# Dispatch of a two-block mixture-of-experts kernel: rows scattered to DRAM buckets, four rows gathered per index, weights applied at eviction

## Chip, cores and metric

One core of one Trainium2 chip runs the whole program in one launch. The metric is the device time of one execution in microseconds (us). TensorE is called PE here (PEld its weight loads), VectorE DVE, ScalarE ACT, GpSimd POOL, SyncE SP.

## What is computed

4096 rows (8 x 512) of 128 numbers pass through four residual blocks. The reference, cut to what matters:

```python
x = x + attn_a(layernorm(x))      # "block 1": cumulative products of cosines, two layernorms, a ReLU MLP 16 -> 512 -> 128
x = x + moe(layernorm(x))         # run 0
x = x + attn_b(layernorm(x))      # linear attention with cos/sin features, 16 heads of 8
x = x + moe(layernorm(x))         # run 1, the same weights

def moe(x):                       # E = 8 experts, TOP_K = 2, N = 4096 rows
    logits = xf @ Wr.T
    topk_vals, topk_idx = top_k(logits, 2)
    w = softmax(topk_vals)
    sort_idx = argsort(topk_idx.reshape(-1))          # stable; 8192 choices in the order of their expert
    rev = sort_idx // 2
    sw = w.reshape(-1)[sort_idx]
    chunks = xf[rev].reshape(8, 1024, 128)            # equal chunks of positions, whatever the counts
    h = gelu(einsum('ecd,edf->ecf', chunks, W1))      # 128 -> 512
    eo = einsum('ecf,efd->ecd', h, W2).reshape(8192, 128)
    return zeros.at[rev].add(eo * sw[:, None])
```

Every choice (a row and one of its two experts) thus has a position from 0 to 8191, and position blocks of 1024 are computed with one expert's weights each. A chunk border need not be where one expert's choices end.

## The kernel before

Rows lie 128 to a tile; four tiles are a group (512 rows), so there are 8 groups of rows, and 16 groups of positions. All x stays in SBUF (`x_all`). Each engine has a program of its own, written by hand with semaphores; nothing is reordered, so an instruction that waits holds all that stand behind it on its engine.

**Block 1** runs in pairs of groups (`run_pairs`, a loop in part). A step has the head of pair i+1 (layernorms "x" and "a", angles, cosines), the tail of pair i (MLP, layernorm "s") and the late part of pair i-1 (layernorm "n", router logits). Each layernorm takes its inverse root on POOL (`root`, L496): DVE writes `var`, POOL raises it to -0.5, ACT applies it. ACT writes the normalised rows to `xf`, SP stores them to `xf_dram`.

**Route** (`route`, on DVE from L995) begins when all logits are there: top two of 8 on all 32 tiles at once (`chain` makes each DVE instruction wait for the one before), positions by three matmuls with triangular matrices, then the inverse of the permutation by 64 one-hot matmuls (L1043, L1047 on DVE, L539 on POOL, L1393 on PE). It leaves `gather_all` (which row stands at a position) and `scatter_all`.

**Experts** (`experts`) takes the 16 position groups. For each, POOL gathers 4 x 128 rows from `xf_dram` (`issue_gather`, L527: four indirect DMAs, 128 rows of 512 bytes each); PE transposes them (`turn`), multiplies up (12 matmuls of 512 columns, F), ACT applies Gelu (L697), PE multiplies down (32 matmuls, L1325), DVE copies the result out of PSUM (L1075). For group g the order on PE is up(g), turn(g+1), down(g). In run 0 SP stores the result in order of positions. In run 1 POOL scatters it (`issue_scatter`, L534: four indirect DMAs) to `y_dram`, in the order gather(g+2), scatter(g).

**Attention** (`attention_step`) runs over the 8 groups of rows, 11 steps from b = -1 to 9: head of b+1, features of b, tail of b-1, late part of b-2 (adds the output, layernorm "t", router logits L1235). The head adds run 0's expert output: POOL gathers two choices of each row from `y_dram` (L578: eight indirect DMAs for a group), DVE weights and adds them (L1186, two times four instructions).

**The end**: SP loads `y_dram` group by group, DVE (six groups) and ACT with POOL (two groups) weight and add, SP stores.

Of the kernel before, what the change touches and what calls it, by code (L numbers as in the profile page):

```python
# [28 lines left out]
P = 128  # L29
GT = 4  # L30
# [64 lines left out]
def build(nc, x_in, fw1, fb1, fw2, fb2, gamma1, beta1, gamma2, beta2, wq, wk, wv, wo, rf, wr, ew1, ew2, out):  # L95
# [16 lines left out]
    NHI = NPOS // P  # L112
    HPC = P // M
    NJ = H // HPC
    assert C == P and FC == 4 and EC == 4 and NJ == 4 and BPE == 2 and NI == 4 and NTS == 64 and NQ == 16

    xf_dram = nc.dram_tensor("xf_dram", [NTOK, C], F32).ap()
    y_dram = nc.dram_tensor("y_dram", [NPOS, C], F32).ap()

    def rows(ap, first_tile, tiles=GT):  # L120
        return ap[bass.ds(first_tile * P, tiles * P), :].rearrange("(t p) c -> p t c", p=P)

    with ExitStack() as ctx:
# [12 lines left out]
        after_tri = sb("after_tri", [P, 3 * P], BF16)  # L136
        ones_row = sb("ones_row", [P, P], BF16)
        iota_lo = sb("iota_lo", [P, P], BF16)
        iota_i = sb("iota_i", [P, P], I32)
        pcol_i = sb("pcol_i", [P, 1], I32)  # L140
        pcol = sb("pcol", [P, 1])
# [22 lines left out]
        logits = sb("logits", [P, NE, NT])  # L164
# [6 lines left out]
        def halves(n):  # L171
# [5 lines left out]
            for k in "xasn"}  # L177
# [13 lines left out]
        xf = two("xf", [P, GT, C])  # L191

        gathered, expert_out = yt, rt
# [27 lines left out]

        kfeat = two("kfeat", [P, GT, 2, H * M])
        qfeat = two("qfeat", [P, 2, NJ, GN])
        lo_hot = kfeat[0][:].rearrange("p a b c -> p (a b c)").bitcast(BF16).rearrange("p (s c) -> p s c", c=P)
        hi_hot = qfeat[0][:].rearrange("p a b c -> p (a b c)").bitcast(BF16).rearrange("p (s k c) -> p s k c", k=2, c=NHI)
        hi_one = kfeat[1][:].rearrange("p a b c -> p (a b c)").bitcast(BF16)[:, 0:NTS * NHI].rearrange("p (s c) -> p s c", c=NHI)
        xb_all = kfeat[0][:].rearrange("p a b c -> p (a b c)").rearrange("p (t c) -> p t c", c=C)
# [3 lines left out]
        y_all = [kfeat[q][:].rearrange("p t s (i c) -> p (t s i c)", c=C)  # L231
                 .rearrange("p (s i t c) -> p s i t c", s=SLOTS, t=GT, c=C) for q in range(2)]
# [8 lines left out]
        xft = [pick[:, :, :, :].rearrange("p s e t -> p (s e t)"), rf_block[:, :, :].rearrange("p h m -> p (h m)")]  # L241
# [42 lines left out]
        xf_stored = [sem(f"xf_stored{q}") for q in range(2)]  # L284
        xf_free = [sem(f"xf_free{q}") for q in range(2)]
        xft_psum, xft_ready, logit_psum, logit_ready = sem("xft_psum"), sem("xft_ready"), sem("logit_psum"), sem("logit_ready")

        gap_ready, gap_exp = sem("gap_ready"), sem("gap_exp")
        picked_ready, count_psum, count_ready, pos_psum = sem("picked_ready"), sem("count_psum"), sem("count_ready"), sem("pos_psum")
        hilo_ready, lo_ready, hi_one_ready, hi_row_ready, hi_col_ready = (  # L290
            sem(n) for n in ("hilo_ready", "lo_ready", "hi_one_ready", "hi_row_ready", "hi_col_ready"))
        inv_psum, index_ready = sem("inv_psum"), sem("index_ready")
# [10 lines left out]
        y_gathered = [sem(f"y_gathered{q}") for q in range(2)]  # L303
        out_ready, shared_out_ready, weighted = sem("out_ready"), sem("shared_out_ready"), sem("weighted")
# [5 lines left out]
            "attt_psum", "attt", "wo_psum", "xf", "xft_psum", "xft", "logit_psum", "logit_read", "wo_used")}  # L310
        b_xf_stored = [sem(f"att_xf_stored{q}") for q in range(2)]
        b_xf_free = [sem(f"att_xf_free{q}") for q in range(2)]
        eo_stored = [sem(f"eo_stored{s}") for s in range(2)]

        def run_pipeline(eng, work, steps=None, marks=0):

            work(Batch(0, -1), head=True, feat=False, tail=False, late=False)
            work(Batch(0, 0), head=True, feat=True, tail=False, late=False)
            work(Batch(0, 1), head=True, feat=True, tail=True, late=False)
            with eng.Fori(0, (NG - 4) // 2) as i:  # L320
                if steps:
                    steps.loop(i, marks)
                for off in (2, 3):
                    work(Batch(i, off), head=True, feat=True, tail=True, late=True)
# [1246 lines left out]
```

## Time and profile before

| | us |
|---|---|
| median of 3 runs (808.74 to 813.78) | 809.43 |
| the profiled execution | 810.96 |
| its span | 809.2 |

| Engine | busy us | share of the span |
|---|---|---|
| PE | 527.9 | 65% |
| PEld | 400.2 | 49% |
| DVE | 458.9 | 57% |
| ACT | 347.8 | 43% |
| POOL | 371.1 | 46% |

How to read it: shares over the whole span say little here, because the stages follow one another and each has another limit. The stages by their first instructions: block 1 to about 172 us, route and the first gathers to 219, experts (run 0) to 333, return of its output to 348, attention to 574, route to 617, experts (run 1) to 783, then the final sum and stores. The 256 indirect DMAs that POOL issues (128 gathers L527, 64 scatters L534, 64 gathers L578) are its main work.

### The profile page before, as it was taken

The page shows a single profiled execution, that of the slowest core. Times are in us where ns is not written, and L with a number is a line of the kernel's source. Part 1 is how long each engine was busy: PE and PEld are TensorE (multiplying, and loading weights), DVE is VectorE, ACT ScalarE, POOL GpSimd, SP SyncE. Part 2 cuts the span into 40 slices and gives each one's busy share as a digit, 9 for nine tenths or more (in the row PEclk, how much of TensorE's full clock was granted, in tenths as well). Part 3 has the DMA queues.
Part 4 walks back from the last instruction along what each step waited for, and adds up shares of the span by engine and source line. Part 5 has one row for each costly group of instructions (what it writes and reads, how often), then busy time and mean ns, then how long its engine had stood idle before and what let it go on. Part 6 is the DMA issues. An engine that isn't in the chain of part 4 may idle for free.

```text
span 809.2 us, 10968 instructions
## 1 busy us (share of the span) xinstructions
PE 527.9 (65%) x3517; PEld 400.2 (49%) x3517; DVE 458.9 (57%) x1440; ACT 347.8 (43%) x559; POOL 371.1 (46%) x434
## 2 busy tenths in 40 slices
PE   1065866721499999436789888875144877777730
PEld 1024534521389999424456556543133766666630
DVE  3847888249623434238999999973593222222217
ACT  3125776633033434128788878861121222222212
POOL 3612242215365553275455455110055677777733
PEclk9998767855589999859999999996555999999985
DMA  8000000000024343310011110000001222222129
GB/s 191 9 0 1 27 0 27 26 27 0 19 80 120 105 129 95 93 45 22 24 34 34 36 32 24 14 14 13 13 1 39 68 79 76 77 78 78 53 76 261
DMA packets 55333, 43.31 MB, mean 54 GB/s; under 512 B 6904, under 2 KB 49024, under 8 KB 55296
## 3 DMA queue, kind: packets, MB, share of 16 engines
q1 hardware_dynamic: 47104, 26.06, 11.9%
q0 software_dynamic: 8192, 16.79, 7.5%
q8 instruction: 18, 0.29, 0.2%
q14 instruction: 19, 0.16, 0.1%
HBM read 28.15 MB, written 14.68 MB: 53 GB/s over the span
## 4 chain that ended last, share of the span: by engine, by line
PE 30%; DVE 22%; POOL 17%; issue 15%; ACT 8%; DMA 4%; SPq 2%; DVEq 0%; POOLq 0%; ACTq 0%
PE TB L1325 11%; POOL pair L527 5%; POOL y_dram L534 4%; POOL y_in L578 4%; PE TB L1393 3%; PE F L1316 2%; PE F L1318 2%; PE F L1317 2%; DMA pair<-xf_dram,gather_idx 2%; DVE kfeat L1043 2%; PE TA L1311 2%; SPq L442 1%; ACT sm L644 1%; PE F L1458 1%; DVE pair L1169 1%
## 5 line engine op out<-in xcount | busy, mean ns | idle before, releaser
L697 ACT ACTIVATE hid<-F 128x1024 f32<-128x1024 f32 x64 | 65.6, 1025 | 225.6 <-PE F L1318 225.6
L527 POOL DMA_INDIRECT pair<-xf_dram,gather_idx x128 | 122.6, 958 | 63.8 <-issue 32.0
L1325 PE MATMUL TB<-ew,hid 128*128 128x128 f32 x1024 | 127.0, 285 | 0.0
L1325 PEld LDWEIGHTS TB<-ew,hid 128*128 128x128 f32 x1024 | 125.0, 203 | 0.3 <-ACT hid L697 0.3
L839 DVE CAST xt_part<-TA 128x512 fp32r<-128x512 f32 x32 | 22.1, 691 | 132.5 <-PE TA L1311 132.5
L534 POOL DMA_INDIRECT y_dram<-pair,scatter_idx x64 | 62.6, 978 | 28.6 <-issue 18.6
L578 POOL DMA_INDIRECT y_in<-y_dram,y_idx x64 | 64.8, 1013 | 22.9 <-issue 16.5
L1311 PE MATMUL TA<-ident,pair 128*128 128x128 f32 x128 | 24.4, 323 | 51.5 <-DMA pair<-xf_dram,gather_idx 51.5
L1316 PE MATMUL F<-xt_part,ew_part 128*128 128x512 f32 x128 | 55.1, 430 | 3.0 <-DVE xt_part L840 3.0
L1318 PE MATMUL F<-xt_part,ew_part 128*128 128x512 f32 x128 | 51.9, 406 | 0.0
L1317 PE MATMUL F<-xt_part,ew_part 128*128 128x512 f32 x128 | 51.8, 405 | 0.0
L1311 PEld LDWEIGHTS TA<-ident,pair 128*128 128x128 f32 x128 | 17.8, 165 | 59.7 <-DMA pair<-xf_dram,gather_idx 38.8
L1163 DVE TENSOR_SCALAR pair<-F 128x1024 f32<-128x1024 f32 x32 | 38.9, 1215 | 9.9 <-PE F L1458 8.3
L585 POOL TENSOR_TENSOR rstd_a<-var_a,neg_half 128x4 f32<-128x4 f32 x8 | 8.3, 1032 | 75.5 <-DVE var_a L1150 75.5
L1393 PE MATMUL TB<-qfeat,kfeat 128*128 128x128 bf16 x128 | 21.3, 288 | 28.9 <-DVE kfeat L1047 28.9
L1075 DVE COPY pair<-TB 128x512 f32<-128x512 f32 x32 | 22.0, 687 | 31.1 <-PE TB L1325 31.1
L1169 DVE TENSOR_TENSOR pair<-F,pair 128x1024 f32<-128x1024 f32 x32 | 38.8, 1212 | 0.5
L539 POOL TENSOR_TENSOR qfeat<-kfeat,iota_lo 128x1024 bf16<-128x1024 bf16 x8 | 20.7, 2612 | 38.7 <-DVE kfeat L1043 38.7
L1506 PE MATMUL TA<-kfeat,pair 128*32 128x256 f32 x512 | 29.3, 380 | 11.2 <-ACT kfeat L732 9.7
L1325 PEld LDWEIGHTS TB<-w2t,hid 128*128 128x128 f32 x256 | 32.1, 205 | 4.4 <-issue 4.1
L1325 PE MATMUL TB<-w2t,hid 128*128 128x128 f32 x256 | 32.3, 288 | 0.0
L1393 PEld LDWEIGHTS TB<-qfeat,kfeat 128*128 128x128 bf16 x128 | 13.3, 104 | 37.5 <-DVE kfeat L1047 30.2
(279 smaller groups left out, 1231.5 us busy)
## 6 DMA issues: line engine op xcount, KB each, us to landing
ew<-in_L_ffn_W SPq DMA_DIRECT2D x32, 256.0 KB, 3.9
xf_dram<-xf SPq DMA_DIRECT2D x16, 256.0 KB, 2.3
y_dram<-pair SPq DMA_DIRECT2D x16, 256.0 KB, 2.5
kfeat<-y_dram SPq DMA_DIRECT2D x16, 256.0 KB, 5.2
x_all<-in_L_attn_a_x SPq DMA_DIRECT2D x8, 256.0 KB, 5.0
pair<-xf_dram,gather_idx POOLq DMA_INDIRECT x128, 2.5
out_dram<-x_all SPq DMA_DIRECT2D x8, 256.0 KB, 4.1
y_in<-y_dram,y_idx POOLq DMA_INDIRECT x64, 2.6
```

Source lines behind the costliest of these rows:

```text
L527: g.indirect_dma_start(gathered[s][:, t, :], None, xf_dram[:, :], bass.IndirectOffsetOnAxis(gather_idx[s][:, t:t + 1], 0))\
L534: g.indirect_dma_start(y_dram[:, :], bass.IndirectOffsetOnAxis(scatter_idx[s][:, t:t + 1], 0), expert_out[s][:, t, :], None).then_inc(scat ...
L578: g.indirect_dma_start(y_in[b.q][:, s, t, :], None, y_dram[:, :], bass.IndirectOffsetOnAxis(y_idx[b.q][:, s, t:t + 1], 0)).then_inc(y_gath ...
L697: a(hid[s][:, 2 * half:2 * half + 2, :], F[:, 2 * half:2 * half + 2, :], ACT.Gelu).then_inc(eh_ready, 1)
L1163: return MARK(v.tensor_scalar(dst, src, ROUND, ROUND, ALU.add, ALU.subtract))
L1169: v.tensor_tensor(dst, src, dst, ALU.subtract).then_inc(S["ang"], 1)
L1311: ins = tr(dst[:, t * P:(t + 1) * P], src(t), ident[:, :])
L1316: mm(dst, w[0], x[0], start=True, stop=False)
L1317: mm(dst, w[1], x[0], start=False, stop=False)
L1318: return mm(dst, w[0], x[1], start=False, stop=True)
L1325: ins = mm(dst[:, t * P:(t + 1) * P], hidden(c, t), w(c), start=(t == 0 and c == 0 and not onto), stop=(t == GT - 1 and c == 3))
L1393: ins = mm(TB[1][:, 0:2 * NHI], lo_hot[:, s, :], hi_hot[:, s, :, :].rearrange("p k c -> p (k c)"), start=(s == 0), stop=(s == NTS - 1))
```

## The change

- A row is stored with four more numbers (token number, code of its first expert, gap between its two logits, a zero): 132 numbers, 528 bytes.
- Each expert gets a bucket of 4096 rows in `xs_dram`. The two choices of a row are ranked as soon as its logits are there: `choose` (top two), `rank` (PE, small bf16 matmuls on top of the running `count`), `locate` (slot = bucket start + rank). POOL then scatters the row twice. Block 1 does it by pairs (`send_pair`: 8 indirect DMAs per call, 2 calls per pair), attention by groups (`send_group`: 4 per call, 2 calls). There are 64 such DMAs in each run. `route`, `xf_dram` and its stores are gone.
- When all counts are there, `bucket_starts` and `find_buckets` work out where positions begin. A gather (`issue_gather`) takes **one** index per partition and brings four consecutive rows (528 numbers). Four rows around each bucket's start are first copied to a place of their own (`fix_rows`: one gather, one store), and group 0 is gathered row by row.
- In `experts` the token, code and gap that came along give the scatter index and the weight: sigmoid of the gap by ACT's Tanh (L686), a few small DVE instructions in `give_rows`, and the eviction multiplies by the weight. Both runs now scatter to `y_dram` by token.
- Attention's head therefore loads `y_in` with plain SP DMAs and adds twice; the end loads all groups likewise and DVE alone adds.
- A tile's rows are now taken as (p t) instead of (t p): a partition holds four consecutive rows, in `x_in`, `y_dram` and `out`.
- `run_pairs` and `run_pipeline` are written out, without hardware loops.
- At the start SP clears `xs_dram` (17.3 MB in 16 DMAs, and a small one) from a zeroed SBUF area.

```diff
     def rows(ap, first_tile, tiles=GT):
-        return ap[bass.ds(first_tile * P, tiles * P), :].rearrange("(t p) c -> p t c", p=P)
+        return ap[bass.ds(first_tile * P, tiles * P), :].rearrange("(p t) c -> p t c", t=tiles)
...
+            def send_pair(i, q):
+
+                pool.wait_ge(slots_ready, i + 1)
+                if i == 0:
+                    pool.wait_ge(xs_cleared, 16 * 17)
...
+                for s in range(SLOTS):
+                    for t in range(GT):
+                        write_rows(idx, s * 2 * GT + q * GT + t, rows_all[:, i * 2 * GT + q * GT + t, :], xs_written[i % 2])
...
                 if late:
                     root("n", -1)
+                    if i > 1:
+                        send_pair(i - 2, 1)
                 if head:
                     root("a", 1)
                 if tail:
                     root("s", 0)
+                    if late:
+                        send_pair(i - 1, 0)
...
-            run_pairs(pool, first_block, step, A_POOL)
+            run_pairs(pool, first_block)
+            for q in range(2):
+                send_pair(NI - 1, q)
...
-                def issue_gather(s):
+                def issue_gather(s, idx):
                     pool.sem_inc(pool_held, 1)
-                    for t in range(GT):
-                        g.indirect_dma_start(gathered[s][:, t, :], None, xf_dram[:, :],
-                                             bass.IndirectOffsetOnAxis(gather_idx[s][:, t:t + 1], 0))\
-                            .then_inc(gathered_in[s], 16)
+                    g.indirect_dma_start(rows_of(s), None, xs_dram[:, :], bass.IndirectOffsetOnAxis(idx, 0)).then_inc(gathered_in[s], 16)
...
                 def work(i, s):
+                    act.wait_ge(meta_ready, nth(i, s, base=run * NB))
+                    act.wait_ge(weight_free, nth(i, s, base=run * NB))
+                    a(half_tanh[s][:, :], meta[s][:, :, GAP - C], ACT.Tanh, scale=0.5).then_inc(tanh_ready, 1)
...
+            def choose(src, nt, row, signal):
+
+                lg, is_t, k_ = src, is_top[:, 0:nt, :], key[:, 0:nt, :]
...
+                    chain(v.tensor_reduce(best, lg, AX.X, ALU.max))
+                    chain(v.tensor_tensor(is_t, lg, tiles(best, nt), ALU.is_equal))
+                    chain(v.tensor_tensor(k_, is_t, bonus_t, ALU.mult))
+                    chain(v.tensor_reduce(code, k_, AX.X, ALU.max))
+                    chain(v.tensor_tensor(pick[:, s, 0:nt, :], k_, tiles(code, nt), ALU.is_equal))
+                    if s == 0:
+                        chain(v.scalar_tensor_tensor(rest[:, 0:nt, :], pick[:, 0, 0:nt, :], -3.0e38, src, ALU.mult, ALU.add))
...
+            def locate(nt, rank, idx, signal):
...
+                chain(v.tensor_tensor(at_slot[:, :, 0:nt, :], pick[:, :, 0:nt, :], pos, ALU.mult))
+                chain(v.tensor_reduce(slot_f[:, :, 0:nt], at_slot[:, :, 0:nt, :], AX.X, ALU.add))
+                v.tensor_copy(idx[:, :, 0:nt], slot_f[:, :, 0:nt]).then_inc(signal, 1)
...
                 def give_rows(i, s, first):
-                    dve.wait_ge(eo_psum, nth(i, s, base=run * NB))
                     if not first:
-                        dve.wait_ge((eo_stored, scattered)[run][s], i * (16, 16 * GT)[run])
-                    if run == 1:
-                        v.tensor_copy(scatter_idx[s][:, :], scatter_all[:, bass.ds(i * (2 * GT) + s * GT, GT)])
-                    v.tensor_copy(expert_out[s][:, :, :].rearrange("p a b -> p (a b)"), TB[s][:, :]).then_inc(eo_ready, 1)
+                        dve.wait_ge(scattered[s], i * (16 * GT) + 16 * GT * (NB // 2) * run)
...
+                    dve.wait_ge(eo_psum, nth(i, s, base=run * NB))
+                    v.tensor_tensor(expert_out[s][:, :, :], TB[s][:, :].rearrange("p (t c) -> p t c", t=GT),
+                                    weight[s][:, :].unsqueeze(2).broadcast_to([P, GT, C]), ALU.mult).then_inc(eo_ready, 1)
...
                 if late:
+                    pe.wait_ge(S["picked"], l_.n())
+                    rank(T_A[:, 0:GT * NE], GT, count[l_.q], S["rank_psum"])
+                if tail:
                     for t in range(GT):
                         ins = mm(T_B[:, t * P:(t + 1) * P], att_t[:, t * P:(t + 1) * P], wot[:, :], start=True, stop=True)
```

How the change moves instructions, first on POOL at the end of block 1. Before, after the layernorm "s" of the last pair, the two roots "n" stand next:

```order
L496 TENSOR_TENSOR rstd_n<-var_n,neg_half 128x4
L497 TENSOR_TENSOR shift_n<-neg_mean_n,rstd_n 128x4
L496 TENSOR_TENSOR rstd_s<-var_s,neg_half 128x4
L497 TENSOR_TENSOR shift_s<-neg_mean_s,rstd_s 128x4
L496 TENSOR_TENSOR rstd_s<-var_s,neg_half 128x4
L497 TENSOR_TENSOR shift_s<-neg_mean_s,rstd_s 128x4
L496 TENSOR_TENSOR rstd_n<-var_n,neg_half 128x4
L497 TENSOR_TENSOR shift_n<-neg_mean_n,rstd_n 128x4
```

At the same place of the change (L507 and L508 are the same two instructions, L488 is a send):

```order
L507 TENSOR_TENSOR rstd_n<-var_n,neg_half 128x4
L508 TENSOR_TENSOR shift_n<-neg_mean_n,rstd_n 128x4
L488 DMA xs_dram<-features,slot_idx 32800x132 x8
L507 TENSOR_TENSOR rstd_s<-var_s,neg_half 128x4
L508 TENSOR_TENSOR shift_s<-neg_mean_s,rstd_s 128x4
L507 TENSOR_TENSOR rstd_s<-var_s,neg_half 128x4
L508 TENSOR_TENSOR shift_s<-neg_mean_s,rstd_s 128x4
L488 DMA xs_dram<-features,slot_idx 32800x132 x8
L507 TENSOR_TENSOR rstd_n<-var_n,neg_half 128x4
L508 TENSOR_TENSOR shift_n<-neg_mean_n,rstd_n 128x4
```

Eight sends came to stand ahead of the roots "s" and eight ahead of the roots "n", as did eight ahead of the roots "x" and eight ahead of the roots "a" of the third step; 24 follow the last roots.

Second, POOL's loop over the experts, in run 1. Before:

```order
L527 DMA pair_0<-xf_dram,gather_idx 128x128 x4
L555 REGISTER_ALU
L534 DMA y_dram<-pair_0,scatter_idx 8192x128 x4
L551 REGISTER_ALU
L527 DMA pair_1<-xf_dram,gather_idx 128x128 x4
```

and of the change, where one gather of 528 numbers per partition stands for four of 128:

```order
L548 DMA pair_0<-xs_dram,gather_idx 128x528
L572 REGISTER_ALU
L553 DMA y_dram<-pair_0,scatter_idx 8192x128 x4
L570 REGISTER_ALU
L548 DMA pair_1<-xs_dram,gather_idx 128x528
```

Eight indirect DMAs per position group became five; in run 0 four (gathers only) became five.

Third, DVE in the middle of an attention step, behind the head's layernorm "h". Before, the logits are copied out of PSUM and the angles of unit 2 follow:

```order
L1150 TENSOR_SCALAR var_x<-mv_x 128x4
L1235 ISA
L1235 COPY logits<-TB 128x4x8
L844 TENSOR_SCALAR pair_0<-pair_0 128x1024
L1163 TENSOR_SCALAR pair_1<-F 128x1024
```

In the change the choice of experts stands between them:

```order
L1264 COPY logit<-TB 128x32
L841 TENSOR_REDUCE top<-logit 128x4
...
L849 TENSOR_TENSOR picked<-pick 128x32
L852 TENSOR_REDUCE tile_count<-picked 128x8
...
L868 TENSOR_TENSOR count<-count,tile_count 128x8
L858 TENSOR_SCALAR row_buf<-place 128x4
L859 TENSOR_TENSOR row_buf<-top 128x4
L825 TENSOR_SCALAR pair_0<-pair_0 128x1024
```

Sixteen small instructions came to stand ahead of the absolute value (L844 before, L825 now) of unit 2's angles; three more (`locate`) stand at the head of each later step.

## Rows read from the trace of the kernel before

**Rows 1.** Busy time by stage: stretch, length, engines busy (count), clock, DMA share, GB/s.

```profile
219.50:333.00 113.50, 111.99 (x768) 101.80 (x768) 39.82 (x73) 41.78 (x39) 56.48 (x60) 0.96 0.36 98
346.00:573.00 227.00, 171.82 (x1374) 112.27 (x1374) 177.19 (x438) 159.27 (x266) 96.45 (x112) 0.92 0.10 27
613.00:783.00 170.00, 124.62 (x768) 110.80 (x768) 42.14 (x90) 41.77 (x39) 121.71 (x127) 0.89 0.23 68
```

**Rows 2.** Timeline of POOL in run 1: start, duration, instruction, idle before.

```profile
691.16 1.00 POOL L534 DMA_INDIRECT y_dram<-pair,scatter_idx  x1 [0.30 <-issue]
...
701.35 1.00 POOL L534 DMA_INDIRECT y_dram<-pair,scatter_idx  x1 [0.30 <-issue]
```

**Rows 3.** The chain in order of time, run 0: the first and last of 16 down products.

```profile
228.24 3.57 PE TB L1325 x32
...
329.44 3.59 PE TB L1325 x32
```

**Rows 4.** Timeline of block 1, end of one step and start of the next.

```profile
108.81 1.29 DVE L951 TENSOR_TENSOR xn<-pair,kfeat 128x512 f32<-128x512 f32 x2
...
115.17 1.01 POOL L496 TENSOR_TENSOR rstd_x<-var_x,neg_half 128x4 f32<-128x4 f32 x1 [8.98 <-DVE var_x L865]
```

**Rows 5.** Timeline of the last pair of block 1, of route, and experts' first transposes.

```profile
158.06 1.01 POOL L496 TENSOR_TENSOR rstd_s<-var_s,neg_half 128x4 f32<-128x4 f32 x1 [12.05 <-DVE var_s L865]
...
166.70 1.01 POOL L496 TENSOR_TENSOR rstd_n<-var_n,neg_half 128x4 f32<-128x4 f32 x1 [6.12 <-DVE var_n L865]
...
176.40 0.21 DVE L940 COPY logits<-TA 128x32 f32<-128x32 f32 x1 [1.50 <-PE TA L1371]
176.64 0.58 DVE L1011 TENSOR_REDUCE top<-logits 128x32 f32<-128x256 f32 x1
177.26 0.43 DVE L1012 TENSOR_TENSOR eq<-logits,top 128x256 f32<-128x256 f32 x1
...
210.62 0.22 DVE L1051 SCALAR_TENSOR_TENSOR row_f<-at_pos 128x64 f32<-128x64 f32 x1
...
219.46 1.08 PE L1311 MATMUL TA<-ident,pair 128*128 128x128 f32 x4 [9.21 <-DMA pair<-xf_dram,gather_idx]
```

**Rows 6.** Timeline of attention: two steps, and a slow gather of the POOL queue.

```profile
429.69 0.88 DVE L1194 TENSOR_TENSOR x_all<-x_all,TB 128x128 f32 x4 [0.72 <-PE TB L1538]
...
435.16 1.13 DVE L1186 SCALAR_TENSOR_TENSOR ct<-y_in,w_stage,x_all 128x128 f32<-128x128 f32 x4
...
453.34 0.88 DVE L1194 TENSOR_TENSOR x_all<-x_all,TB 128x128 f32 x4 [0.73 <-PE TB L1538]
...
461.77 1.77 POOL L578 DMA_INDIRECT y_in<-y_dram,y_idx  x1 [0.30 <-issue]
```

**Rows 7.** Timeline: last logits of attention, and first transposes of run 1.

```profile
573.68 0.21 DVE L1235 COPY logits<-TB 128x32 f32<-128x32 f32 x1 [6.81 <-PE TB L1491]
...
616.57 1.08 PE L1311 MATMUL TA<-ident,pair 128*128 128x128 f32 x4 [9.02 <-DMA pair<-xf_dram,gather_idx]
```

**Rows 8.** Timeline: attention's first sum of expert outputs; the last loads and sums.

```profile
348.40 1.14 DVE L1186 SCALAR_TENSOR_TENSOR ct<-y_in,w_stage,x_all 128x128 f32<-128x128 f32 x4 [12.46 <-DMA y_in<-y_dram,y_idx]
...
783.75 13.04 SPq L442 DMA_DIRECT2D kfeat<-y_dram  x16
...
804.31 2.17 DVE L1118 SCALAR_TENSOR_TENSOR x_all<-kfeat,w_slot,sm 128x128 f32<-128x128 f32 x8
```

**Rows 9.** The page's part 2: GB/s moved, in 40 equal slices of the span.

```profile
GB/s 191 9 0 1 27 0 27 26 27 0 19 80 120 105 129 95 93 45 22 24 34 34 36 32 24 14 14 13 13 1 39 68 79 76 77 78 78 53 76 261
```

**Rows 10.** The page's DMA issues: queue, count, KB each, us from issue to landing.

```profile
ew<-in_L_ffn_W SPq DMA_DIRECT2D x32, 256.0 KB, 3.9
...
pair<-xf_dram,gather_idx POOLq DMA_INDIRECT x128, 2.5
```

**Rows 11.** Timeline of ACT in run 0, from one loop iteration to the next.

```profile
249.20 1.28 ACT L697 ACT_TABLE_LOAD   x1
253.56 1.03 ACT L697 ACTIVATE hid<-F 128x1024 f32<-128x1024 f32 x1 [3.07 <-PE F L1318]
```

More of the change, by code:

```diff
@@ new lines, in build @@
+        gather_all = sb("gather_all", [P, NL], I32)
+        bucket_code = sb("bucket_code", [P, NTS])
+        meta = two("meta", [P, GT, RW - C])
+        in_first = two("in_first", [P, GT])
+        half_sign = two("half_sign", [P, GT])
+        half_tanh = two("half_tanh", [P, GT])
+        signed = two("signed", [P, GT])
+        weight = two("weight", [P, GT])
+        FW = GT * 2 * H * M
+        features = sb("features", [P, 4 * FW])
+        kfeat = [features[:, q * FW:(q + 1) * FW].rearrange("p (t s n) -> p t s n", t=GT, s=2) for q in range(2)]
@@ L309, in build @@
             "proj_psum", "ang", "abs", "feat", "kvt_psum", "kvt", "kv_psum", "kvm", "num_psum", "num", "numt_psum", "att",
[L310 to L324, printed above, removed]
-            if steps:
-                steps.end((NG - 4) // 2)
-            work(Batch(0, NG - 2), head=True, feat=True, tail=True, late=True)
-            work(Batch(0, NG - 1), head=False, feat=True, tail=True, late=True)
-            work(Batch(0, NG), head=False, feat=False, tail=True, late=True)
-            work(Batch(0, NG + 1), head=False, feat=False, tail=False, late=True)
@@ L333, in build @@
-        ATT_POOL, ATT_DVE = 6, 30
-        A_POOL, A_DVE = 8, 60
-        def run_pairs(eng, work, steps=None, marks=0):
-            work(-1, head=True, tail=False, late=False)
-            work(0, head=True, tail=True, late=False)
-            with eng.Fori(1, NI - 1) as i:
-                if steps:
-                    steps.loop(i, marks, 1)
-                work(i, head=True, tail=True, late=True)
-            if steps:
-                steps.end(NI - 1)
-            work(NI - 1, head=False, tail=True, late=True)
-            work(NI, head=False, tail=False, late=True)
@@ L349, in pair_tiles, with run_pipeline @@
-        def pair_tiles(i, d, q):
-            return bass.ds(i * (2 * GT) + (d * 2 * GT + q * GT), GT)
-        VECTOR_GROUPS, SHARED_GROUPS = (0, 1, 3, 4, 6, 7), (2, 5)
-        HS = 4
-        CPS = NTS // HS
-        def hot_part(n):
-            return slice(n * CPS, (n + 1) * CPS)
+            "attt_psum", "attt", "wo_psum", "xf", "xft_psum", "xft", "logit_psum", "logit_read", "wo_used",
+            "y_used", "picked", "rank_psum", "slots")}
+        def run_pipeline(eng, work):
+            for n in range(-1, NG + 2):
+                work(Batch(0, n), head=n + 1 < NG, feat=0 <= n < NG, tail=0 <= n - 1 < NG, late=0 <= n - 2 < NG)
@@ L361, in build, with run_pairs @@
+        def run_pairs(eng, work):
+            for i in range(-1, NI + 1):
+                work(i, head=i + 1 < NI, tail=0 <= i < NI, late=i > 0)
+        def pair_tiles(i, d, q):
+            return slice((i + d) * (2 * GT) + q * GT, (i + d) * (2 * GT) + (q + 1) * GT)
         block = ctx.enter_context(nc.Block())
@@ L1094, in experts @@
                 with dve.Fori(1, NE // 2 - 1) as k:
[L1095 removed]
+                    step.loop(k, 18, 1)
                     expert(k, 0)
@@ L1222, in attention_step @@
                 if head:
-                    step.after(h_tok)
                     h_tok = stats_of("h", h)
```

636 lines of the change are left out of this document (333 added, 303 removed).

## Prediction, before the change was run

> **What bounds the kernel now.** I read the stages first, then in each stage the engine that never waits. Run 1 of the experts takes 170 us with POOL busy 121.7 us of it, run 0 takes 113.5 us with PE busy 112.0 [rows 1]. In run 1 POOL's queue is solid: from one position group's first scatter to the next group's, 8 indirect DMAs pass in 701.35 - 691.16 = 10.19 us, 1.27 each with 0.30 between two of them [rows 2]. In run 0 PE sets the pace: from 228.24 to 329.44 there are 15 groups, 6.75 us each [rows 3]. So run 1 loses 3.4 us per group to POOL.
>
> In block 1 the chain goes round DVE, POOL, ACT and PE. POOL itself is idle (the root "x" waited 8.98 us for DVE's `var_x`), but whatever is queued ahead of a root on POOL holds the chain [rows 4]. The same at its end: root "s" at 158.06, root "n" at 166.70, last logits at 176.40, first transposes of the experts at 219.46 [rows 5]. Route is thus 43 us of nearly serial small work, and again 573.68 to 616.57 in front of run 1 [rows 7]. Attention is DVE's: 177 of 227 us busy [rows 1], and between 429.69 and 453.34, one step of 23.65 us, its wait at the head is 0.72 us [rows 6].
>
> The sum is made against the profiled execution, 810.96 us; the median of the runs shown is 1.5 us lower.
>
> **Block 1 and first dispatch: +23.2.** Prices: a chained DVE instruction on 64 numbers took 0.22 us and about 0.04 to the next; on 256 numbers a reduction took 0.58 and a product 0.43 [rows 5], so a reduction on 64 is put at 0.31 with its gap. `choose` on eight tiles is 4 reductions, 8 others, and the counts: 4 x 0.31 + 8 x 0.26 + 0.5 = 3.8; running count and note 0.65; `locate` 0.85; two logits copies go (0.26). That is 5.0 us of DVE per pair. Below, the DVE's own waits could swallow it (0); above, at the prices of 256 numbers, 8. A send costs what a scatter does, 1.27, a call of 8 costs 10.2 [rows 2].
>
> Now the queue, in times of before plus shift. First pair's slots: `xn` ends at 110.1 [rows 4], plus 4.2 and 0.85 is 115.1; eight sends run until 125.8. Behind them stands root "x", at 115.17 before, now due at 120.2: held 5.6 us. Root "a" waits for the next eight (0.7). With the next pair's 5.0 the shift is 5.0 + 5.6 + 0.7 + 5.0 = 16.3. In the last pair eight sends hold root "s" (158.06) by 4.2 more, `locate` adds 0.9, and the next eight sends hold root "n" by 8.4: it moves from 166.70 to 196.5 [rows 5]. Last logits 206.2; choice 3.8, ranks on PE 1.6, slots 0.9: 212.5. Then 16 sends stand bare: 20.4 us from 213.2, last landed at 234.8. `find_buckets` (some 24 DVE instructions, about 8 us) lies under them; without them it would cost its 8. Then the index gather and four gathers, 6.4 us, last landed at 242.7: transposes there instead of at 219.46, **+23.2**. The ranks of earlier pairs are hidden: PE waits there for DVE's split anyway.
> Bounds: POOL alone needs 64 x 1.27 plus about 17 us of roots after 115.1, which gives +3; with every send at the slowest single indirect DMA seen, 1.77 + 0.30 [rows 6], it is +51.
> A rule speaks against this part. The Trainium skill ("SBUF — State Buffer", section "SBUF: two separate sides") says that while DVE runs an fp32 copy in its two-port mode GpSimd can't write its descriptors, so an indirect DMA starves; it gives no share for a mixed stream as here. Its own result is the fourth rival.
> Clearing 17.3 MB: at the 261 GB/s of the last slice [rows 9] 66 us from about 17, done at 84, before the first send at 115: 0. If it were not, each us late is a us.
>
> **Run 0: +2.3 and -4.5.** POOL's five DMAs are 6.4 us, under PE's 6.75. But the loop is closed: a group's down product ends, eviction and handover 1.6, four scatters 5.1, then the gather for three groups on, landing L, then transposes and down product 4.1; two groups per round: (10.8 + L)/2. L is 2.5 us for 64 KB and 3.9 for pairs of 256 KB [rows 10]; 264 KB in 128 pieces is put between, 3.0: 6.9 us per group, 15 x 0.15 = **+2.3** (from 0 at 2.5, to +8 at 3.9). Output: run 0's last product ends at 333.03, the first sum began at 348.40 [rows 3, 8], 15.4 us. Now eviction and four scatters to landing 7.9 and two plain loads 3.9 [rows 10]: -3.6; two full-width adds for eight instructions save 0.9: **-4.5**.
> Tanh: the loop reloads its table once per iteration at 249.20, done 3.1 us before the Gelu of 253.56 [rows 11]. Now two loads and a Tanh, 2.8 us, fit the 4.4 us from 249.20: 0. The skill ("ScalarE: Activation LUTs", "What ACT_TABLE_LOAD costs") states about 2.66 us for a switch, drain included; two would be 5.3. That is rival five.
>
> **Attention: +16.2.** Per full step `choose` on 32 numbers is 2.8, counts and note 0.65, so 3.45; the head's sum saves 0.9 and its weight copy 0.1 [rows 6]; `locate` (0.7) falls into the 0.72 wait; ranks ahead of the output product 0.4: +2.85. b=0 and 1 save 1.0 each, b=2 to 6 cost 5 x 2.85 = 14.2, b=7 and 8, where DVE has waits that swallow a third, 2.0 each: **+16.2**. Sends take the places of the eight gathers per step, at the same price: 0. Below 0 if ACT and PE set the step; above 8 x 4.2 = 34.
>
> **Second dispatch: -18.0.** Before 42.9 [rows 7]. Now choice 3.3, ranks and slots 1.8, handover 0.8, eight sends 10.2 and 1.2 to land, five gathers 6.4 and 1.2: 24.9.
>
> **Run 1: -43.4.** Before 783.75 - 616.57 = 167.2 [rows 7, 8]. Now run 0's own length 113.6 + 2.3 and 7.9 for the last scatters: 123.8.
>
> **End: -3.** DVE's sums end at 806.5, 9.7 us after the last of 16 loads was issued at 796.8 [rows 8]; a load takes 3.9 to land [rows 10] and one group's sum will take 1.3, so they can end at 802. But 6.3 MB at 261 GB/s [rows 9] are 24 us from 783.75 on, 807.9, and the kernel ends 1.3 behind that now: half of the 4.5 and a little, -3. Between 0 and -6.
>
> Sum: 23.2 + 2.3 - 4.5 + 16.2 - 18.0 - 43.4 - 3.0 = -27.2, so 783.8; by the median 782.3. I say **783**.
>
> **Rivals.**
> 1. Sends hide (0.10): slots come early enough that no root is held, only POOL's load counts, +3 to +10 in block 1. For it: POOL waited for DVE at each root [rows 4, 5]. Against: the code puts eight sends directly ahead of each. 767.
> 2. The gather lands late (0.10): at L = 3.9, 7.35 us per group, 2 x 15 x 0.45 = +13.5: 797.
> 3. Price by bytes (0.05): POOL's time per indirect DMA grows with the row. A 2112-byte row like four of 512 leaves eight prices per group in both runs: run 1 gains nothing (+43), run 0 takes 10.2 per group (+50): 877. Every row of before is 512 bytes, so nothing excludes it.
> 4. Starved sends, **the one on the other side** (0.07): in block 1 DVE works beside POOL, and sends take 1.77 + 0.30. +51 - 23 there and 8 x 0.8 = 6 in the second dispatch: 783 + 34 = 817, and more where roots are held again. It decides from a mean send of about 1.45 us on (pitch 1.75: half that price brings +17). For it: one gather at 1.77 [rows 6]; against: it stood alone in its step, and attention's pace shows no such queue.
> 5. Tables (0.08): if two switches don't fit 4.4 us, 1.1 us in each of 15 iterations: +16: 799.
>
> **How the numbers follow.** Forecast 0.60, with its own range 770 to 797. Over 1% (what this kernel's measurement tells from no change) is below 801 or above 817.5. Faster: the forecast, rival 1 and about half of 2 and 5, 0.80; same: the rest of those, 0.07; slower: 3, 4 and a tail, 0.13. The range 766 to 808 leaves out 3, 4 and tails, 0.2.
>
> **What would show it.** In the profile after: first transposes of run 0 near 243 and root "n" of the last pair behind eight sends; groups of 6.8 to 7.0 us in both runs, with a wait of PE for the gather; steps of attention of 26.5 us; transposes of run 1 about 25 us behind the last logits. I am wrong if sends differ much from 1.27 us, if a gather of 528 numbers is dearer than one of 128 on POOL, or if the long straight programs make an engine wait for its instructions, which no row prices.

## The result, and the profile after

The changed kernel takes 805.9 us (median of 20 runs), the kernel before 812.0 in the runs beside it: a ratio of 0.9929, interval 0.9914 to 0.9944. That is 0.7% faster; I had said 783, which is 3.3%. The profiled execution of the changed kernel spans 803.4 us, 5.8 less than before, where the sum had 27.2 less. The stages can be laid side by side, since the same events end them (us; "forecast" is the value before plus the terms of the prediction):

| stage | from, to | before | forecast | after |
|---|---|---|---|---|
| block 1, first dispatch | start, first transposes of run 0 | 219.5 | 242.7 | 244.4 |
| run 0 with output | to the first root "x" of attention | 133.2 | 131.0 | 140.7 |
| attention | to the last logits | 221.0 | 237.2 | 243.6 |
| second dispatch | to the first transposes of run 1 | 42.9 | 24.9 | 25.4 |
| run 1 | to the first load of y | 167.2 | 123.8 | 129.6 |
| end | to the last instruction | 25.5 | 22.5 | 19.6 |

The marks of the column "after", from the timelines of PE, POOL, DVE and SP:

```profile
244.43 1.11 PE L1345 MATMUL TA<-ident,pair 128*128 128x128 f32 x4 [31.56 <-DMA pair<-xs_dram,gather_all]
385.17 1.04 POOL L590 TENSOR_TENSOR rstd_x<-var_x,neg_half 128x4 f32<-128x4 f32 x1 [8.07 <-DVE var_x L1179]
628.79 0.19 DVE L1264 COPY logit<-TB 128x32 f32<-128x32 f32 x1 [6.85 <-PE TB L1534]
654.17 1.12 PE L1345 MATMUL TA<-ident,pair 128*128 128x128 f32 x4 [21.61 <-DMA pair<-xs_dram,gather_all]
783.78 1.28 SPq L423 DMA_DIRECT2D features<-y_dram  x3
```

So 21.3 us are missing against the forecast. Three stages hold them: run 0 +9.7, attention +6.4, run 1 +5.8. The two dispatches came out nearly as worked out (+1.8 and +0.5), and the end gave 2.9 back. From the page after, the lines that answer to the ones shown of before:

```profile
span 803.4 us, 10751 instructions
PE 510.0 (63%) x3475; PEld 387.6 (48%) x3475; DVE 458.0 (57%) x1608; ACT 358.3 (45%) x579; POOL 385.9 (48%) x490
...
PEclk9998757585557999997799899999986559999995
...
GB/s 211 427 422 6 0 9 33 18 47 32 41 45 44 126 98 93 87 129 88 47 27 27 28 45 18 48 28 14 19 24 27 48 50 80 92 129 96 93 53 313
...
L553 POOL DMA_INDIRECT y_dram<-pair,scatter_idx x128 | 125.1, 977 | 93.6 <-DVE pair L1104 60.5
...
L488 POOL DMA_INDIRECT xs_dram<-features,slot_idx x64 | 64.7, 1011 | 44.7 <-DVE slot_idx L875 25.7
...
pair<-xs_dram,gather_idx POOLq DMA_INDIRECT x28, 3.5
```

POOL is no longer the solid queue of [rows 2]: over both runs it waited 60.5 us for DVE's eviction ahead of the scatters. A gather of 528 numbers costs POOL about what one of 128 did, but lands after 3.5 us (last line), where 3.0 was put in.

**Block 1** shows the queue as foretold. Sends stand ahead of each root; `var_x` is done at 119.99 (the second at 120.16), its root starts at 126.26:

```profile
116.20 1.20 POOL L488 DMA_INDIRECT xs_dram<-features,slot_idx  x1 [9.12 <-DVE slot_idx L875]
...
125.28 0.96 POOL L488 DMA_INDIRECT xs_dram<-features,slot_idx  x1 [0.30 <-issue]
126.26 1.05 POOL L507 TENSOR_TENSOR rstd_x<-var_x,neg_half 128x4 f32<-128x4 f32 x1
...
136.29 2.73 POOL L488 DMA_INDIRECT xs_dram<-features,slot_idx  x1 [0.30 <-issue]
...
197.90 0.96 POOL L488 DMA_INDIRECT xs_dram<-features,slot_idx  x1 [0.30 <-issue]
198.88 1.04 POOL L507 TENSOR_TENSOR rstd_n<-var_n,neg_half 128x4 f32<-128x4 f32 x1
```

**The experts.** The gather that PE waits for, issued at 277.20, is followed on SP by two weight loads of 256 KB; its transposes start 3.99 us behind the gather's issue:

```profile
277.20 0.98 POOL L548 DMA_INDIRECT pair<-xs_dram,gather_idx  x1 [0.31 <-issue]
277.50 0.34 SPq L387 DMA_DIRECT2D ew<-in_L_ffn_W  x1
277.93 0.38 SPq L388 DMA_DIRECT2D ew<-in_L_ffn_W  x1
281.19 0.66 PE L1345 MATMUL TA<-ident,pair 128*128 128x128 f32 x4 [1.10 <-DMA pair<-xs_dram,gather_idx]
```

The windows between such transposes (one round is two groups; after the length stand the busy times of PE, PEld, DVE, ACT and POOL, the granted clock, the DMA share and GB/s):

```profile
266.31:281.19 14.88, 13.78 (x97) 12.37 (x97) 7.06 (x22) 7.09 (x8) 9.65 (x10) 1.00 0.33 106
...
296.35:311.87 15.52, 13.79 (x96) 12.36 (x96) 6.98 (x22) 7.08 (x8) 10.46 (x11) 1.00 0.35 104
311.87:327.67 15.80, 13.77 (x97) 12.37 (x97) 7.23 (x22) 7.08 (x8) 10.46 (x11) 1.00 0.35 105
327.67:344.33 16.66, 15.40 (x97) 13.99 (x97) 7.02 (x22) 7.08 (x8) 9.13 (x10) 0.90 0.27 84
```

At full clock a round of run 0 takes 14.9 to 15.8 us with PE busy 13.8, where 13.8 was forecast for the whole round (run 1: 14.6 to 15.3). One round of run 0 stands at a granted clock of 0.90 and takes 1.6 us more of PE.

**Attention.** From one root "a" to the next, 439.43 to 577.69, five steps take 27.65 us each; forecast was 26.5. Three of them, by the waits of DVE from 468 to 550:

```profile
DVE pair L1192 <- PE F L1499: 4.2, 3, 1.9
DVE x_all L1225 <- PE TB L1585: 0.9, 3, 0.3
DVE at_slot L873 <- PE TA L1372: 0.6, 1, 0.6
```

and one of them in the chain that ended last (idle pieces of 0.04 us and less between the lines are left out):

```profile
505.65 0.20 DVE top L841
...
508.73 0.16 DVE row_buf L859
508.89 0.61 DVE pair L825
509.53 1.15 ACT features L723
510.68 1.55 ACT ct L706 x4
512.27 0.67 PE TB L1345 x4
512.96 0.61 ACT xt_part L699
513.61 1.81 PE F L1499 x6
```

The choice (L841 to L859, 3.2 us) runs first, and only then DVE's L825, which releases ACT's `features`; `ct`, the next group's normalised rows, is queued behind that on ACT, then PE, and DVE waits for PE's product.

### The profile page after: what moved, and what is told of

It reads as the page before. It is cut to its first block, busy times and chain, and to the rows that moved or that the text cites. A ratio compares the mean times of both kernels' runs of the same rounds, so it can differ in the third digit from the quotient of the medians.

```text
span 803.4 us, 10751 instructions
## 1 busy us (share of the span) xinstructions
PE 510.0 (63%) x3475; PEld 387.6 (48%) x3475; DVE 458.0 (57%) x1608; ACT 358.3 (45%) x579; POOL 385.9 (48%) x490
## 4 chain that ended last, share of the span: by engine, by line
PE 20%; DVE 17%; POOL 12%; DMA 10%; issue 9%; ACT 5%; POOLq 0%; SPq 0%; DVEq 0%
PE TB L1359 8%; POOL y_dram L553 7%; DMA pair<-xs_dram,gather_idx 7%; POOL xs_dram L488 4%; PE F L1499 3%; PE TA L1345 2%; DVE pair L1198 2%; ACT ct L706 2%; DVE pair L1104 1%; DVE x_all L1212 1%; PE TB L1585 1%; DVE pair L1192 1%; DVE order_key L1241 1%; ACT features L723 1%; PE TB L1345 1%
## 5 line engine op out<-in xcount | busy, mean ns | idle before, releaser
L553 POOL DMA_INDIRECT y_dram<-pair,scatter_idx x128 | 125.1, 977 | 93.6 <-DVE pair L1104 60.5
L1359 PE MATMUL TB<-ew,hid 128*128 128x128 f32 x1024 | 121.3, 278 | 0.0
L1359 PEld LDWEIGHTS TB<-ew,hid 128*128 128x128 f32 x1024 | 118.5, 194 | 0.4 <-ACT hid L689 0.4
L488 POOL DMA_INDIRECT xs_dram<-features,slot_idx x64 | 64.7, 1011 | 44.7 <-DVE slot_idx L875 25.7
L488 POOL DMA_INDIRECT xs_dram<-row_buf,slot_idx x64 | 65.8, 1028 | 22.3 <-issue 22.3
L1345 PEld LDWEIGHTS TA<-ident,pair 128*128 128x128 f32 x128 | 15.2, 145 | 79.9 <-DMA pair<-xs_dram,gather_all 53.3
L686 ACT ACTIVATE half_tanh<-meta 128x4 f32<-128x4 f32 x32 | 6.7, 208 | 92.1 <-DVE meta L1086 91.9
L1192 DVE TENSOR_SCALAR pair<-F 128x1024 f32<-128x1024 f32 x32 | 38.9, 1216 | 12.5 <-PE F L1499 12.5
L723 ACT ACTIVATE features<-pair,half_pi 128x1024 f32<-128x1024 f32 x32 | 36.5, 1141 | 16.3 <-DVE pair L825 16.3
L1104 DVE TENSOR_TENSOR pair<-TB,weight 128x512 f32<-128x512 f32 x32 | 22.1, 691 | 35.9 <-PE TB L1359 35.6
L1549 PE MATMUL TA<-features,pair 128*32 128x256 f32 x512 | 31.0, 396 | 13.0 <-ACT features L723 13.0
L1499 PE MATMUL F<-ew_part,xt_part 128*128 128x512 f32 x96 | 32.0, 478 | 5.5 <-ACT xt_part L699 5.5
```

Of the source, the lines that this page charges most:

```text
L488: g.indirect_dma_start(xs_dram[:, :], bass.IndirectOffsetOnAxis(idx[:, k:k + 1], 0), row, None).then_inc(signal, 16)
L553: g.indirect_dma_start(y_dram[:, :], bass.IndirectOffsetOnAxis(scatter_idx[s][:, t:t + 1], 0), expert_out[s][:, t, :], None).then_inc(scat ...
L723: a(dst[1], ang_abs[r].rearrange("p (a b) -> p a b", a=2), ACT.Sin, bias=half_pi[:, 0:1], scale=-TWO_PI)\
L1192: return MARK(v.tensor_scalar(dst, src, ROUND, ROUND, ALU.add, ALU.subtract))
L1345: ins = tr(dst[:, t * P:(t + 1) * P], src(t), ident[:, :])
L1359: ins = mm(dst[:, t * P:(t + 1) * P], hidden(c, t), w(c), start=(t == 0 and c == 0 and not onto), stop=(t == GT - 1 and c == 3))
```

## Experiments

All are edits of the changed kernel; each ratio is to the kernel before, run on the same chip. The medians of the kernel before lay at 810.7 to 812.0, so a difference in us between two experiments can be off by about 1.

**e1: gathers ahead of the scatters.** POOL asks for the next group before it scatters the present one; index and buffer are free by then, since DVE takes the rows in ahead of the eviction.

```diff
-                def work(i, s, ahead):
-                    if ahead:
-                        pool.wait_ge(gather_idx_ready, nth(i, s, base=run * (NB - 2)))
-                        issue_gather(s, gather_idx[s][:, 0:1])
...
+                def rows_back(i, s):
                     pool.wait_ge(eo_ready, nth(i, s, base=run * NB))
                     issue_scatter(s)
 
+                def work(i, i_next):
+                    next_gather(i, 1)
+                    rows_back(i, 0)
+                    next_gather(i_next, 0)
+                    rows_back(i, 1)
+
+                next_gather(0, 0)
...
```

`next_gather` holds the two lines taken out of `work`.

> Theory (the gather's landing is inside the closed loop): in the changed kernel two position groups take 14.9 to 15.2 us in both runs (scatters at 272.14, 287.01, 302.18), and the circle is gather 4.0, transposes and down product 4.2, eviction and handover 1.6, four scatters 5.1 = 14.9. With POOL issuing the next gather ahead of the four scatters instead of behind them, the landing leaves the circle and PE sets the pace: 6.7 to 6.9 us per group in both runs, 15 x 0.7 x 2 = -21 us, near 785. Rival A (PE, DVE or POOL simply has 7.5 us of work per group): pace stays at 7.5, total within 2 us of 806. Rival B (POOL's price bounds): 7.2 and -9 us.

783.4 us, ratio 0.9666 (0.9631 to 0.9701): 22.5 less than the changed kernel, as the theory said. Its rounds in run 0, in the same columns:

```profile
264.44:278.01 13.57, 13.57 (x97) 12.43 (x96) 7.03 (x22) 7.09 (x8) 9.65 (x10) 1.00 0.37 119
278.01:291.58 13.57, 13.57 (x97) 12.43 (x96) 7.00 (x22) 7.09 (x8) 10.13 (x10) 1.00 0.37 113
```

PE is busy for the whole round, 6.79 us per group, in run 1 as well. The landing in the circle is thus shown as the cause of the two experts' stages: with it outside, nothing else holds PE.

**e2: the choice moved behind the division.** Only the copy of the logits stays where it was.

```diff
                     v.tensor_copy(logit[:, 0:GT, :], ...).then_inc(S["logit_read"], 1)
+
+                def choose_now():
                     dve.wait_ge(S["logit_read"], l_.n())
                     choose(logit[:, 0:GT, :], GT, row_buf[l_.q], S["picked"])
...
                 if head:
                     dve.wait_ge(S["axt"], h.n())
                     v.tensor_tensor(xt_part[h.q][1][:, :], ...)
+                if late:
+                    choose_now()
+                if head:
                     tok = round_(h, 0, not feat)
```

> Theory (the choice stands ahead of work that ACT waits for): attention steps of the changed kernel take 27.3 us in the mean, 0.85 more than the sum of the added DVE work; DVE waits 1.8 to 2.3 us for the projection of the next group, where it waited 0.8 before. With the choice moved behind the division, into that wait, the step falls by about the wait, 1.7 us in 6 steps plus less in the last ones: 25.5 us per step, -9 to -11 us in all, near 796. Rival A (DVE's own busy time sets the step): no change, 806. Rival B (the slots come later and hold the next step's head): the wait for the rank grows by as much as is won, 804 to 808.

792.4 us, ratio 0.9767 (0.9740 to 0.9793), 13.5 less; 9 to 11 were expected. From the first root "a" of attention to the last (seven steps) its profiled execution, at 798.5 us the longest of the eight, takes 170.6 us, the changed kernel 182.6 and the kernel before 158.1. DVE's waits over three steps, 465 to 543, no longer have PE's product in them:

```profile
DVE xt_part L1304 <- ACT xt_part L699: 1.5, 1, 1.5
DVE mv_a L1172 <- DVE stats_a L1164: 0.6, 4, 0.2
```

So of the 24.5 us that these seven steps had grown by, 12.0 were the place of the choice, not its work; the work left costs 12.5, 1.8 per step.

**e3: weight loads one group later.**

```diff
-                        sp.wait_ge(eo_psum, i * 4 + (2 * e + 2 + run * NB))
+                        sp.wait_ge(eo_psum, i * 4 + (2 * e + 3 + run * NB))
```

> Two weight loads of 256 KB are issued 0.3 and 0.7 us behind the very gather that PE waits for (277.20 and 277.50): that gather lands after 3.9 to 4.3 us, the others after 3.3 to 3.5. Here SP issues the loads one group later. Theory (the collision makes the late gather): the landing that PE waits for falls to 3.4, the pair of groups to 14.3 us, 2 x 7 x 0.6 = -8 us, near 798. Rival (the 264 KB of the gather itself, or the scatters beside it, make it late): no change, 806. Second rival (the weights then come too late, or hit the scatters): slower, 808 to 815.

800.3 us, ratio 0.9868 (0.9840 to 0.9897), 5.6 less, where 8 was expected. Five rounds of run 0 and two of run 1 fall to 14.3 to 14.6, but then run 1 has one at the lower clock, and the last round of run 0 and the last three of run 1 take 14.7 to 15.1:

```profile
265.50:279.90 14.40, 13.79 (x97) 12.29 (x97) 7.01 (x22) 7.16 (x9) 9.70 (x11) 1.00 0.37 110
279.90:294.24 14.34, 13.85 (x97) 12.28 (x97) 6.98 (x22) 6.97 (x9) 9.54 (x11) 1.00 0.37 110
698.43:715.96 17.53, 15.47 (x97) 14.04 (x97) 6.97 (x22) 6.67 (x8) 9.64 (x10) 0.90 0.28 88
```

In the first rounds the gather that PE waits for now lands after 3.3 to 3.5 us, where it took 3.9 to 4.3 with the loads beside it. So of the 1.1 us by which the landing was under-sized, some 0.4 are the gather itself and the rest is the collision. The slow round of run 1 shows it once more: POOL had slipped, the weight loads were issued at 702.85 and 703.27 right behind the gather of 702.84, and that gather took 4.61 us. PE waited 2.06 us for it, and its clock was 0.72 in the 3.2 us behind that wait.

**e4: one table load per round in place of two.** The gap goes through Gelu, which gives a wrong weight, so this kernel leaves out the sigmoid and only its time counts. The trace still has one load per round, 16 in all in place of 32.

```diff
-                    a(half_tanh[s][:, :], meta[s][:, :, GAP - C], ACT.Tanh, scale=0.5).then_inc(tanh_ready, 1)
+                    a(half_tanh[s][:, :], meta[s][:, :, GAP - C], ACT.Gelu, scale=0.5).then_inc(tanh_ready, 1)
```

> This kernel computes the weight with Gelu in place of Tanh (a wrong weight), so that ACT switches no table in the loop of the experts. Theory (the two table loads of 1.28 us lie in waits of ACT): within 2 us of 806, groups as before at 7.5 us. Rival (the switches are in the circle of a group): 1 us per pair of groups or more, 2 x 7 x 1.1 = -15 us, 791.

805.0 us, ratio 0.9918 (0.9891 to 0.9946): no change that can be told. Its rounds at full clock are 14.7 to 15.8, as with Tanh.

**e5: sends laid into POOL's waits.** Calls of eight become pieces of 3 to 12, after roots "n" and "s" and after the slots.

```diff
+            cut = ((3, 10), (3, 11), (4, 16))
...
                     root("n", -1)
                     if i > 1:
-                        send_pair(i - 2, 1)
+                        send_pair(i - 2, cut[i - 2][0], cut[i - 2][1])
...
                     root("s", 0)
+                    if i > 1:
+                        send_pair(i - 2, cut[i - 2][1], 16)
                     if late:
-                        send_pair(i - 1, 0)
+                        send_pair(i - 1, 0, cut[i - 1][0])
```

> Theory (in block 1 the sends hold the roots, as the first term of the prediction has it): in the changed kernel eight sends stand ahead of each late root: root x is held 6.2 us (var_x done at 120.0, root at 126.3), a 3.5, s 4.2, and the last n 8.3; these are 22 us of the chain, of which the sends of the last pairs, then standing bare, take back some. Cut into calls of 3 to 8 sends that lie in POOL's waits (after n, after s, after the slots), the last logits come near 190 instead of 208.6 and the first transposes of the experts near 230 instead of 244.4: -13 to -15 us, near 792. Rival (POOL's own load of 64 sends and the roots bounds block 1, holds or not): at most -4, 802. Rival (DVE's added 5 us per pair is the shift): 806.

804.1 us, ratio 0.9903 (0.9872 to 0.9934): 1.8 less, which its interval doesn't tell from the changed kernel; 792 was expected, a miss. But block 1 did what was expected; the first transposes come 14.6 us earlier:

```profile
117.22 1.04 POOL L508 TENSOR_TENSOR rstd_x<-var_x,neg_half 128x4 f32<-128x4 f32 x1 [0.16 <-DVE var_x L907]
229.79 0.48 PE L1347 MATMUL TA<-ident,pair 128*128 128x128 f32 x1 [34.10 <-DMA pair<-xs_dram,gather_all]
```

Not all of that is the edit: 2.9 us of it lie ahead of the first send (113.33 here, 116.20 in the changed kernel), where nothing was changed. From the first send to the first transposes it is 116.5 us against 128.2. The same stretch takes 128.2 to 128.4 in e1 to e4 and 116.0 to 117.3 in e6 to e9, so the spread sends are worth 11 to 12 us there.

Run 0 then took 149.2 us up to root "x" (140.7 in the changed kernel) and run 1 135.2 (129.6). Two of its rounds with the transposes that begin them, then the 2.2 us ahead of the first of them and its own first 3.2:

```profile
268.20 1.03 PE L1347 MATMUL TA<-ident,pair 128*128 128x128 f32 x4 [2.04 <-DMA pair<-xs_dram,gather_idx]
285.59 0.66 PE L1347 MATMUL TA<-ident,pair 128*128 128x128 f32 x4 [1.99 <-DMA pair<-xs_dram,gather_idx]
...
268.20:285.59 17.39, 15.40 (x96) 14.00 (x97) 7.01 (x22) 7.09 (x8) 10.15 (x11) 0.90 0.30 92
285.59:301.47 15.88, 13.77 (x96) 12.35 (x96) 7.05 (x22) 7.09 (x8) 10.34 (x11) 1.00 0.33 100
...
266.00:268.20 2.20, 0.16 (x2) 0.00 (x1) 0.00 (x0) 1.02 (x1) 1.59 (x3) 1.00 0.82 270
268.20:271.40 3.20, 3.20 (x16) 3.20 (x17) 1.99 (x8) 0.21 (x1) 2.35 (x3) 0.52 0.13 41
```

PE waited 2.0 us for the gather, and behind that wait the granted clock was 0.52 for 3.2 us, that is close to 1.2 GHz, before it was back at 2.4. Four rounds in run 0 and one in run 1 stand at 0.90. All others are longer too, 15.5 to 16.1. The trace shows two things in them: in ten of the twelve rounds one of the four scatters ahead of the gather took 1.48 us in place of 0.96 (two such in the changed kernel), and the gather landed after up to 4.7 us. So the gain was made in block 1 and lost in the circle of the experts (8.5 us in run 0, 5.6 in run 1); the next runs test that.

**e8: e1 and e5 together.**

> The sends of block 1 laid into POOL's waits brought the first transposes of the experts from 244.4 to 229.8, but the kernel only from 805.9 to 804.1: in its profile four rounds of two groups in run 0 and run 1 stand at a granted clock of 0.90 and take 17.3 to 17.6 us, and its rounds at 1.00 take 15.5 to 15.9. Theory (the gain is real and was lost again in the experts' circle, where PE waits 1 to 2 us per round for a gather): with the gathers ahead of the scatters, PE never waits, every round takes 13.6 us and the gain comes through: 783.4 - 12 to -15 = 769 to 771. Rival (block 1's gain is lost elsewhere, in attention or at the start, whatever the experts do): 781 to 784.

773.1 us, ratio 0.9535 (0.9509 to 0.9561): 10.3 less than e1 alone, with all rounds at 13.6 us and full clock.

**e9: e3 and e5 together.**

> Spread sends, gathers where the changed kernel has them, weight loads one group later. Theory (the long rounds come from the gather that collides with the weight loads and from the clock that falls in rounds with long waits of PE): rounds of 14.3 to 14.6 us with few at 0.90, so most of the block's gain shows beside that of the later loads: 800.3 - 10 to -14 = 786 to 790. Rival (spread sends gain only 2 us unless the gathers run ahead): 798.

788.5 us, ratio 0.9719 (0.9697 to 0.9742): 11.8 less than e3 alone, rounds of 14.3 to 15.6 and none at 0.90. Spread sends are worth 10 to 12 us in the whole kernel too, if PE's waits in the experts are taken away or kept short.

**e6: e1, e2 and e5 together.**

> The three moves together: gathers ahead of scatters in the experts (-22.5 alone), the choice behind the division in attention (-13.5 alone), the sends of block 1 in POOL's waits. If they lie in three separate stages the gains add: 806 - 22.5 - 13.5 - 14 = 756, and the kernel is 6 to 7% faster than before. If one takes the cover of another (the end's loads, the slots of the second run), 762 to 768.

759.9 us, ratio 0.9365 (0.9336 to 0.9394), between what the two theories said. Gains of 22.5, 13.5 and 10.3 (e8) from 805.9 make 759.6, so they add; 756 took too much for the sends.

**e7: e6 and e3 together.**

> The same with the weight loads one group later. Theory (once the gathers run ahead, their landing hides, and so does the collision): equal to the kernel without this edit, within 2 us. Rival (PE still waits for gathers that the loads delay): 3 to 5 us faster. Second rival (weights late for the split at a group of 6.8 us): slower by 5 us and more.

759.5 us, ratio 0.9354 (0.9326 to 0.9382): the same as e6. Once the gathers run ahead, the collision costs nothing.

## Why the prediction was wrong, point by point

**Block 1 and first dispatch, +23.2: measured +25.0.** Right in place and size; the last logits came at 208.6 (206.2 said). With the same block 1, e1 to e4 have their first transposes at 242.7 to 244.7, so a match closer than 2 us would be luck. Root "x" was held 6.1 us (5.6 said), "s" 4.2 (4.2), the last "n" 8.3 (8.4); root "a" 3.3 where 0.7 was said, because two of the eight sends ahead of it took 1.54 and 2.73 us. e5 shows the mechanism: with holds of 0, 0, 4.1 and, for "a", 2.1 us, 11.8 come back behind the first send. The 64 sends took 1.01 us in the mean, so the rival of starved sends, deciding from 1.45, did not come. The one of 2.73 us, from 136.29, lies beside uninterrupted DVE work, and e5 has one of 2.74 at the same place of the program; but the sends at 139.32 and 140.58 lie beside DVE work as well and took 0.95 and 0.96. The Trainium skill ("SBUF — State Buffer", "SBUF: two separate sides") has a GpSimd DMA wait for its descriptors while DVE copies fp32 in its two-port mode. DVE made no such copy beside the slow send (it ran L945, L948 and L894), and no run here separates DVE's port from other causes.

**Clearing, 0: right.** It moved 427 GB/s, not 261, and was over in the third slice of the page, by 60 us; the first send waited for DVE's slots.

**Run 0, +2.3: measured +12.3. This is the first step that failed**, and in run 1, which was set to "run 0's own length", it failed again (+6.1 to the end of the last product). The formula (10.8 + L)/2 held: with the landings of the chain, 3.9 to 4.3, it gives 14.7 to 15.1 per round; measured are 14.9 and 15.2 in the first two, and 15.4 to 15.8 in three more, in which scatters took up to 1.49 us in place of 0.96. What was mis-sized is L, "put between, 3.0". Over six rounds of run 0 (266.31 to 359.76) 93.4 us stand against 82.8 forecast: 6.9 of the difference are landings of 3.9 to 4.3 in place of 3.0, 1.6 the round at the lower clock, 1.3 scatters slower than 0.96 us, and 0.8 is left. L is 3.3 to 3.5 by itself, and 3.9 to 4.3 because the code issues two weight loads 0.3 and 0.7 us behind just that gather. Its range did reach to 3.9, with +8 where its own formula gives +9, and rival 2 had this case at 0.10; it should have been the likeliest, for the collision can be read from the code: SP waits for the same product that frees the scatters. Nor did any term price what a wait of PE does to the clock: each round at 0.90 costs 1.6 us more.

**Output of run 0, -4.5: measured -4.8** (370.35, end of the last product, to 385.17, 14.8 us instead of the 19.65 to root "x" before).

**Tables, 0: right.** The trace shows it, once per round:

```profile
273.34 1.02 ACT L689 ACTIVATE hid<-F 128x1024 f32<-128x1024 f32 x1 [0.34 <-PE F L1352]
274.38 1.28 ACT L686 ACT_TABLE_LOAD   x1
275.68 0.21 ACT L686 ACTIVATE half_tanh<-meta 128x4 f32<-128x4 f32 x1
275.91 1.28 ACT L689 ACT_TABLE_LOAD   x1
278.74 1.03 ACT L689 ACTIVATE hid<-F 128x1024 f32<-128x1024 f32 x1 [1.55 <-PE F L1352]
```

Both loads and the Tanh take 2.8 us, and ACT then still waits 1.55 us for PE; e4, without the second load, is not faster. The Trainium skill ("ScalarE: Activation LUTs", "What ACT_TABLE_LOAD costs") states 2.66 us per switch, about half of it a drain; two such switches would be rival 5. Here the load alone shows, with 0.02 us on either side of it.

**Attention, +16.2: measured +22.6. This is the second step that failed.** The first groups saved 1.9 of the 2.0 said; the seven steps after them cost 24.5 instead of 18.2. The step that misled is "attention is DVE's": the choice was costed as DVE time alone. DVE was only just the bound. Before, its only waits per step, of 0.83 and 0.73 us, already showed a second chain, through ACT and PE, that ends level with it (DVE's timeline of the kernel before, the second row is in [rows 6]):

```profile
449.40 1.22 DVE L1163 TENSOR_SCALAR pair<-F 128x1024 f32<-128x1024 f32 x1 [0.83 <-PE F L1458]
```

The choice was put ahead of the instruction that releases that chain, so both chains grew by 3.2, and DVE paid its own work and a wait. The work alone (e2) costs 1.8 per step, less than the 2.85 forecast, as it lies partly in waits.

**Second dispatch, -18.0: measured -17.5. Run 1, -43.4: measured -37.6**, short for run 0's reason. POOL's price did not grow with the row (rival 3): 0.98 us in the mean for 2112 bytes per partition against 0.96 for 512.

**End, -3: measured -5.9.** Mis-sized, in the kernel's favour: the term took 261 GB/s, the mean of one slice [rows 9], for what the loads and stores can reach, and the changed kernel moved 427 GB/s while it cleared `xs_dram` and 321 in this stage. Its 16 loads were issued in 8.0 us where the kernel before took 13.0, and the stage took 19.6.

Together: +1.8 in block 1, +9.7 in run 0 with its output, +6.4 in attention, +0.5 in the second dispatch, +5.8 in run 1, -2.9 at the end make 21.3, from a forecast span of 782 to 803.4. e1 undoes what the landing cost, and comes to 783.4, the forecast's number. That is luck: attention's 6.4 too many are made up by experts that run faster than forecast (6.79 us, not 6.9, which is 3.3 over both runs) and by the end's 2.9.

## What to carry to other kernels

Where two engines and a DMA pass one buffer round, write the circle down and ask which transfer in it lands beside another one; then take it out of the circle by order alone: ask for the next rows before handing back the present ones. An engine that seems to be the bound but has short waits (here 0.83 and 0.73 us per step) may have a second chain just behind it: look for the instruction that releases that chain, and put new work behind it. And a gain ahead of a stage in which PE waits can be lost again in that stage, as e5's was; close the waits first, then count.

## What the runs showed that I had not expected

Waits of PE of about 2 us cost more than themselves: the granted clock stood at 0.52 for the 3.2 us behind one of them, and a round of 13.8 us of PE work then took 15.4. It doesn't follow each such wait (the round from 285.59 began behind one of 1.99 us and stayed at 1.00, as did one of run 1 behind 2.35 us), and what decides it stays open. With 11.8 us won in block 1 the kernel gained 1.8; the same edit gained 10.3 where PE never waited. Why one scatter per round took 1.48 us in most of e5's rounds stays open as well. Each of these began 0.05 us behind the same DVE instruction, the subtraction on the expert's weights (L823 there, L821 in the changed kernel), but so did scatters of 0.96 us in other rounds.
